# Smaller units, one sum bank per step and a last tile in portions, in a sparse graph-attention kernel

### What does this kernel compute?

```python
def gnn(inp, adj, W1, b1, a1, a2, b2):
    h = inp @ W1 + b1
    e = leaky_relu((h @ a1)[:, None] + (h @ a2)[None, :] + b2, 0.2)
    attention = softmax(where(adj > 0, e, -1e12), axis=1)
    return elu(attention @ h)

def reference(x, adj, W1, b1, a1, a2, b2):
    h = maximum(layernorm(x), 0.0)
    return x + gnn(h, adj, W1, b1, a1, a2, b2)      # x: 8192 x 256 float32
```

### What does the change do?

- Units are 8, then eleven of 4, four of 2 and four of 1 tile. A one-tile unit has a shortlist of 24 from one step; its eight parts are merged.
- The column parts of a unit stand side by side, (j * split + part), so a step's four chunks all belong to that step: its sums go to bank k % 2 alone, and the column numbers and the maxima are done for each step instead of for pairs. In the unit of 8 a chunk is two row blocks of 1024 columns; elsewhere one row block of 2048 columns as before.
- tile_steps has other constants and follows the ring of rows.
- In a step VectorE makes the logits first, then finishes a tile, then shortens and lists the step before, then makes weights, then takes the maxima, then places indices. TensorE weighs a tile at the end of its step, instead of behind the second chunk of the next one. ScalarE takes the exponents in the same step.
- The last tile is gathered, given logits and weights and summed in portions of 4, 2 and 2 pairs; all checks but one are made before it.

```diff
-UNIT_TILES = (8,) * 5 + (4,) * 4 + (2,) * 4
+UNIT_TILES = (8,) + (4,) * 11 + (2,) * 4 + (1,) * 4
-GATHER_STEPS = 0.8
+TABLE_STEPS = 9.0
+GATHER_STEPS = 0.82
+INDEX_LAG = 2.25
+ROWS_LAG = 0.05
+SUMS_LAG = 1.5
+LAST_CUTS = ((0, 4), (4, 6), (6, 8))
...
     def columns(self, j, part):
-        return (part * self.n + j) * PIECE
-
-    def chunk(self, j, c):
-
-        e = j % 2 * CHUNKS + c
-        part = e // self.n
-        return e % self.n, self.columns(j - j % 2, part), part
+        return (j * self.split + part) * PIECE
+
+    def chunk(self, c):
+
+        if self.n == OCTET:
+            return 2 * c, 0
+        return c % self.n, 2 * (c // self.n)
...
-    steps, free = [], 0.0
+    steps, summed, free = [], [], TABLE_STEPS
     for u in units:
-        ready = u.final + 2.6
-        for _ in range(u.n):
-            free = max(free, ready) + GATHER_STEPS
-            steps.append(int(free + 0.2))
-            if u.final == STEPS - 1:
-                steps[-1] = max(STEPS, steps[-1])
-    for t in range(2, len(steps)):
-        steps[t] = max(steps[t], steps[t - 2] + 1)
+        for t in range(u.tile0, u.tile0 + u.n):
+            free = max(free, u.final + INDEX_LAG, summed[t - RING] if t >= RING else 0.0) + GATHER_STEPS
+            step = math.ceil(free + ROWS_LAG)
+            if t >= 2:
+                step = max(step, steps[t - 2] + 1)
+            if u.final == STEPS - 1 or step >= STEPS:
+                step = max(step, STEPS, steps[t - 1] + 1)
+            steps.append(step)
+            summed.append(step + SUMS_LAG)
     return steps
...
+    def cuts(t):
+
+        if t < last_tile:
+            return [(t + 1, 0, PAIRS)]
+        return [(t + 1 + n, lo, hi) for n, (lo, hi) in enumerate(LAST_CUTS)]
...
                 for h in range(2):
+                    if u.n == OCTET:
+                        rows, lhs, ends = slice(0, P), scaled[:, block + h, :], block + h == u.n - 1
+                    elif u.n > 1:
+                        rows = slice((part + h) * u.groups, (part + h + 1) * u.groups)
+                        lhs, ends = scaled[:, block, 0:u.groups], block == u.n - 1
+                    else:
+
+                        rows = slice(part * u.groups, (part + 2) * u.groups)
+                        lhs, ends = scaled[:, h, 0:2 * u.groups], h == 1
                     for s in range(PIECE // SUB):
                         cols = slice(s * SUB, (s + 1) * SUB)
-                        last = nc.tensor.matmul(sums[h][rows, cols], scaled[:, at, 0:u.groups],
-                                                signs[:, n % SIGN_RING, h, cols], start=False, stop=(at == u.n - 1))
+                        last = nc.tensor.matmul(sums[k % 2][rows, cols], lhs, signs[:, n % SIGN_RING, h, cols],
+                                                start=False, stop=ends)
...
-                if k < STEPS and k % 2 == 0:
-                    for h in range(2):
-                        number_columns(k + h, unit_of_step[k])
+                if k < STEPS:
+                    number_columns(k, unit_of_step[k])
...
-                    if c == 1:
-                        for t in tiles(k - 1):
-                            weigh(t)
-                if k == STEPS:
-                    turn_slots(len(units) - 1)
...
+                if k - 1 in number:
+                    turn_slots(number[k - 1])
+                for t in tiles(k):
+                    weigh(t)
...
-                dve.wait_ge(packs_done, (k | 1) * CHUNKS + CHUNKS)
+                dve.wait_ge(packs_done, (k + 1) * CHUNKS)
...
-            for k in range(last_step + 1):
+            for k in range(STEPS):
                 for t in tiles(k):
-                    make_logits(t)
+                    make_logits(t, t + 1, 0, PAIRS)
+                for t in tiles(k - 2):
+                    finish(t)
+                if k >= 1:
+                    list_step(k - 1, listing)
+                if k == HEAD:
+                    begin_scores(setup)
+                for t in tiles(k):
+                    make_weights(t, t + 1, 0, PAIRS)
                 if k < HEAD:
                     for c in range(CHUNKS):
                         project_beside(k * CHUNKS + c)
-                elif k < STEPS and k % 2 == 1:
-                    for of in (k - 1, k):
-                        take_top(of, unit_of_step[of])
+                else:
+                    take_top(k, unit_of_step[k])
...
+            for k in range(STEPS + 1, last_step + 1):
+                for t in tiles(k - 1):
+                    invert(t)
+                if last_tile in tiles(k):
+                    check_all(setup)
+                if last_tile in tiles(k - 1):
+                    check_last(setup)
+                for t in tiles(k):
+                    for n, lo, hi in cuts(t):
+                        make_logits(t, n, lo, hi)
+                        make_weights(t, n, lo, hi)
```

More of the change, by code:

```diff
@@ L1 @@
+import math
 import numpy as np
@@ L131, in gat_kernel, with shortlists_of, short, shortlists_to @@
         tiles_at.setdefault(k, []).append(t)
-    last_step = step_of[-1] + 4
+    last_tile, last_step = TILES - 1, step_of[-1] + 2
     def tiles(k):
         return tiles_at.get(k, [])
+    def shortlists_of(u):
+        return max(1, u.n // 2)
+    def short(u):
+        return SHORT if u.n > 1 else SHORT_ALONE
+    def shortlists_to(i):
+        return sum(shortlists_of(v) for v in units[:i + 1])
+    def cuts(t):
+        if t < last_tile:
+            return [(t + 1, 0, PAIRS)]
+        return [(t + 1 + n, lo, hi) for n, (lo, hi) in enumerate(LAST_CUTS)]
     with ctx:
@@ L235, in gat_kernel @@
         rows_in = [sem(f"rows_in{i}") for i in range(RING)]
+        last_rows_in = [sem(f"last_rows_in{i}") for i in range(len(LAST_CUTS))]
         apart_ready = sem("apart_ready")
@@ L450, in _ @@
             pool.wait_ge(attend_ready, 1)
-            for i, u in enumerate(units):
-                pool.wait_ge(index_ready, i + 1)
+            for n, u in enumerate(units):
+                pool.wait_ge(index_ready, n + 1)
                 for t in range(u.tile0, u.tile0 + u.n):
@@ L456, in _ @@
                         pool.wait_ge(pv_done, t - RING + 1)
[L457 to L461, removed]
+                    for i, (_, lo, hi) in enumerate(cuts(t)):
+                        landed = rows_in[t % RING] if t < last_tile else last_rows_in[i]
+                        for q in range(lo, hi):
+                            pool.indirect_dma_start(
+                                out=gathered[:, t % RING, q, 0:ROW], out_offset=None, in_=table,
+                                in_offset=bass.IndirectOffsetOnAxis(ap=index[:, t * PAIRS + q:t * PAIRS + q + 1], axis=0),
+                                bounds_check=N - 1, oob_is_err=False).then_inc(landed, 16)
             pool.wait_ge(checks_ready, 1)
@@ L526, in _ @@
                         rectify_beside(k * CHUNKS + c)
-                    if c == 0:
-                        for t in tiles(k - 1):
+                    if c == 1:
+                        if k > STEPS:
+                            for t in tiles(k - 1):
+                                normalise(t)
+                        for t in tiles(k):
                             exponents(t)
-                    if c == 1:
+                    if c == 2:
+                        if k <= STEPS:
+                            for t in tiles(k - 1):
+                                normalise(t)
                         for t in tiles(k - 2):
-                            normalise(t)
-                    if c == 2:
-                        for t in tiles(k - 3):
                             store(t)
@@ L622, in weigh @@
                 q = t % 2
-                pe.wait_ge(weights_ready, GROUP_COLS * (t + 1))
                 if t >= 2:
                     pe.wait_ge(acts_done, t - 1)
-                for i in range(PAIRS):
-                    last = nc.tensor.matmul(out_ps[q], weights[:, q, i, :], gathered[:, t % RING, i, :],
-                                            start=(i == 0), stop=(i == PAIRS - 1))
+                for n, lo, hi in cuts(t):
+                    pe.wait_ge(weights_ready, GROUP_COLS * n)
+                    for i in range(lo, hi):
+                        last = nc.tensor.matmul(out_ps[q], weights[:, q, i, :], gathered[:, t % RING, i, :],
+                                                start=(i == 0), stop=(i == PAIRS - 1))
                 last.then_inc(pv_done, 1)
@@ L646, in _ @@
                             turn(k * CHUNKS + c + 2)
[L647 to L657, removed]
-                            weigh(t)
-                if k == STEPS:
-                    turn_slots(len(units) - 1)
-                for t in tiles(k + 1):
-                    if t % OCTET == 0 and t > 0:
-                        spread_s1(t // OCTET)
+                    if c == 0:
+                        if k == HEAD:
+                            pe.wait_ge(h_read, BATCHES)
```

(81 more changed lines are left out.)

121 lines of the change are left out of this document (78 added, 43 removed).

### What does the profiler show before the change?

The page is one execution under the profiler, slowest core; times in us unless marked ns, Lnnn a source line. Parts: engine busy times, 40 slices in busy tenths (PEclk is TensorE's granted clock), DMA queues, the critical chain, the costliest instruction groups (busy, mean ns, idle before and its releaser), DMA issues.

```text
span 929.3 us, 10284 instructions
## 1 busy us (share of the span) xinstructions
PE 671.5 (72%) x2654; PEld 398.0 (43%) x2654; DVE 510.0 (55%) x2272; ACT 593.9 (64%) x498; POOL 548.1 (59%) x557
## 2 busy tenths in 40 slices
PE   1688788557768858777876778768778687777674
PEld 0456556124434534343533544335344445344363
DVE  7666775722474446533564156465655375766652
ACT  0556558766667766866777677677668577566411
POOL 2111112277737773777557772777777777777762
PEclk9999999778797979887977898799989897889777
DMA  8899999999999999999999999999999999999321
GB/s 304 310 378 345 353 364 343 410 399 402 359 394 400 401 402 406 409 400 401 405 410 402 401 378 417 401 401 375 405 390 388 402 382 404 380 403 359 111 68 47
DMA packets 82570, 337.11 MB, mean 363 GB/s; under 512 B 16438, under 2 KB 37498, under 8 KB 49744
## 3 DMA queue, kind: packets, MB, share of 16 engines
q1 hardware_dynamic: 46160, 277.50, 76.4%
q0 software_dynamic: 27136, 50.57, 15.3%
q10 hardware_dynamic: 9216, 8.39, 2.6%
HBM read 344.85 MB, written 16.81 MB: 389 GB/s over the span
## 4 chain that ended last, share of the span: by engine, by line
PE 26%; POOL 20%; DVE 19%; issue 18%; DMA 9%; ACT 6%; POOLq 1%; ACTq 0%; DVEq 0%
POOL gathered L458 20%; PE ps L627 12%; PE ps L587 9%; DVE winners L765 6%; ACT signs L475 6%; DMA adj_sb<-adj 5%; DMA gathered<-table,index 4%; PE ps L565 3%; DVE stats L676 2%; DVE remaining L775 2%; DVE shortlists L772 1%; DVE gathered L704 1%; DVE slots L772 1%; DVE exp_out L864 1%; POOLq L458 1%
## 5 line engine op out<-in xcount | busy, mean ns | idle before, releaser
L458 POOL DMA_INDIRECT gathered<-table,index x512 | 516.8, 1009 | 222.6 <-issue 153.5
L475 ACT ACTIVATE signs<-adj_sb,below 128x2048 bf16<-128x2048 int32 x256 | 505.0, 1997 | 90.5 <-DMA adj_sb<-adj 86.7
L587 PE MATMUL ps<-signs,scaled 128*128 128x512 bf16 (+2 forms) x1024 | 285.7, 426 | 93.2 <-ACT signs L475 93.2
L627 PE MATMUL ps<-gathered,weights 128*128 128x258 f32 x1024 | 268.5, 422 | 12.5 <-DVE weights L847 12.4
L627 PEld LDWEIGHTS ps<-gathered,weights 128*128 128x128 f32 x1024 | 217.2, 215 | 69.0 <-DVE weights L847 17.9
L587 PEld LDWEIGHTS ps<-signs,scaled 128*128 128x128 bf16 (+2 forms) x1024 | 102.0, 109 | 245.1 <-ACT signs L475 121.1
L765 DVE MAX8 winners<-ps 128x8 f32<-128x128 f32 x512 | 104.4, 279 | 93.4 <-PE ps L587 93.3
L576 PE MATMUL ps<-column,column_lhs 128*128 128x512 bf16 x128 | 49.2, 476 | 102.3 <-DVE winners L765 98.0
L828 DVE TENSOR_TENSOR logits<-s_spread,gathered 128x64 f32<-128x64 f32 x64 | 14.1, 221 | 183.8 <-DMA gathered<-table,index 183.6
L446 POOL DMA_DIRECT2D table<-gathered x32 | 23.5, 735 | 119.1 <-DVE s_cols L708 119.1
L510 ACT ACTIVATE relu_out<-ps,recip 128x256 f32<-128x256 f32 x64 | 29.9, 468 | 94.4 <-DVE recip L857 94.3
(11 more groups left out here) (96 smaller groups left out, 396.5 us busy)
## 6 DMA issues: line engine op xcount, KB each, us to landing
adj_sb<-adj SPq DMA_DIRECT2D x256, 1024.0 KB, 12.5
table<-gathered POOLq DMA_DIRECT2D x32, 257.0 KB, 8.1
x_sb<-x SPq DMA_DIRECT2D x16, 512.0 KB, 10.0
gathered<-table,index POOLq DMA_INDIRECT x512, 6.1
out<-result ACTq DMA_DIRECT2D x64, 128.0 KB
w_ext<-L_gnn_W SPq DMA_DIRECT2D x1, 256.0 KB, 3.8
bound<-L_gnn_a SPq DMA_DIRECT2D x2, 128.0 KB, 6.5
w_ext<-L_gnn_b SPq DMA_DIRECT2D x1, 128.0 KB, 3.9
```

The lines of the kernel that those rows point to most:

```text
L458: pool.indirect_dma_start(out=gathered[:, t % RING, q, 0:ROW], out_offset=None, in_=table, in_offset=bass.IndirectOffsetOnAxis(ap=index[:, ...
L475: nc.scalar.activation(signs[:, n % SIGN_RING, :, :], adj_sb[:, n % ADJ_RING, :, :], ACT.Sign, bias=below[:, :]).then_inc(signs_done, 1)
L587: last = nc.tensor.matmul(sums[h][rows, cols], scaled[:, at, 0:u.groups], signs[:, n % SIGN_RING, h, cols], start=False, stop=(at == u.n - 1))
L627: last = nc.tensor.matmul(out_ps[q], weights[:, q, i, :], gathered[:, t % RING, i, :], start=(i == 0), stop=(i == PAIRS - 1))
```

### What were the times without the change?

| | before |
|---|---|
| median of 3 runs | 934.2 us (924.73 to 935.04) |
| profiled execution, its own time | 931.1 us |
| its span in the trace | 929.3 us |
| mean granted TensorE clock | 0.876 |
| TensorE busy | 671.5 us (72%) |
| ScalarE busy | 593.9 us (64%) |
| GpSimd busy | 548.1 us (59%) |
| VectorE busy | 510.0 us (55%) |
| DMA | 337.11 MB, mean 363 GB/s |
| chain that ended last | PE 26%, POOL 20%, DVE 19%, issue 18%, DMA 9%, ACT 6% |

### Faster or slower?

Slower: a run takes 1.0% more time than it did.

| | before | after |
|---|---|---|
| median | 933.12 us (924.73 to 935.04, 4 runs) | 938.91 us (937.99 to 940.17, 4 runs) |
| ratio | | 1.0103 (95%: 1.0074 to 1.0132) |
| span of the profiled execution | 929.3 us | 936.9 us |
| mean granted TensorE clock | 0.876 | 0.800 |
| TensorE busy | 671.5 us | 612.0 us |

The change made the kernel 1.0% slower by the ratio over the runs (the two medians alone are 0.6% apart) where I had forecast 2% faster. The last five rows of the table say where to look: the gathers begin 11 us earlier, end 2 us later, and what follows them has grown by 5.6 us, although the last tile was cut in portions to shorten just that.

A forecast was written before the change was run, and what follows sets the result against it. The DMA-bound stream and GpSimd's gathers were taken as limits, the end set by gathers left after the stream. 934.2 - 12 (gathers) - 4.6 (portions) - 1 (checks) - 4 (banks) + 1 (merging): about 913 us, range 898 to 930.

The forecast's parts named there:

- the forecast's savings of 20.6 us: Whole kernel: 12 us from earlier last gathers, 4.6 from portions, 1 from early checks, 4 from alternating banks, less 1 for merging.
- the later bound: End of the gathers: last gathers wait for tile 59's sums to free row buffers, ending at 898 us, 12 us saved.
- the faster stream: Adjacency stream: less TensorE waiting on VectorE gains 0 to 10 us, taken as 4, since full DMA lets little through.
- the merge: Last chain: merging eight parts costs some 1 us.
- Weighing in portions: After the last gather: two of eight pairs are left for the end, 6.1 us becomes 1.5, saving 4.6.
- the early checks: Kernel's end: making checks early gives about 1 us.
- The two bounds: End of the gathers: GpSimd's remaining 16 tiles give near 895 us; the ring of row buffers gives 898 us.
- GpSimd's backlog: Gathers: from 139 us before the stream ends, 16 tiles take 166 us, ending near 895 us.
- the sums of tile 59: Row-buffer ring: they come about 20 us after the stream's last sums at 868 us; 10.4 us more gives 898.
- Alternating the sum banks: Stream: takes away much of TensorE's 98 us of waits on VectorE; gains 0 to 10 us, taken as 4.
- The slower side that I had named: Stream: late-freed rows block VectorE, stalling most steps half to one microsecond; ends near 955 us; chance of slower 0.06.

### Why was the prediction wrong?

**Main cause.** The forecast was 913 us (898 to 930); measured were 938.9 us, 1.0% slower than before. Behind the last indices five tiles are still to be weighed, before the change and after it. In the steps of the stream the changed VectorE makes logits first, but behind the stream its order is another (the last lines of the diff): the reciprocal of a tile, and on ScalarE its two normalising activations, stand ahead of the next tile's logits or exponents. So TensorE stands still between weighings, 2.1 us each time and 3.5 before the last: they started at 897.1, 904.5, 910.3, 917.9 and 925.1 us, for 3.7 to 6.6 us of work each. Before, four of the five were through at 910.1 us, while the gathers still ran to 911.5, and the last started at 915.5. The first of the five also started 5.6 us later than before, since the last indices came 8.1 us later (896.6 us); that alone would have been made good, as the kernel with the order turned shows, whose last indices came at 894.9 us. With only this order turned, the next tile first, the kernel took 924.5 us, 14.4 us less and 0.6% faster than before.

**Where the miss lies.** Counted on the spans, the forecast's savings of 20.6 us would have given 908.7 us; it was 936.9, 28.2 more. 11.2 of them lie behind the end of the last gather: that stretch was to shrink by 5.6 us (17.8 before) and grew by 5.6. The other 17.0 lie ahead of it: the last gather was to end 15 us earlier, by the later bound, the faster stream and the merge together, and ended 2.0 later.

**Weighing in portions saves 4.6 us at the end, the early checks 1.** The path is what failed here. This step took the last tile's rows for what comes last. They had landed at 915.1 us, when tile 61 was still being weighed; the last tile's logits were made at 923.5, all portions were there, and its weighing took the full 6.6 us. The early checks stood on the path themselves, 1.65 us between the reciprocal of tile 62 and the last logits. With the order turned, the last weighing ended 4.5 us behind the last gather, 10.1 before the change, and the rest took 6.0 us instead of 7.6: 5.7 us by the portions and 1.7 by the checks. The savings were there, even larger than put, but locked.

**The last gathers end at 898 us.** They ended at 913.5 (the forecast read the start of the last gather, 910.5, as the end before; it ended at 911.5, so the miss is 1 us less). The two bounds were named rightly, GpSimd's backlog and the sums of tile 59, and the second held, but its terms were mis-sized. The stream's last sums were taken for 868 us; they ended at 877.9. The sums of tile 59 were put 20 us behind that and ended 24.5 behind it (902.4): the last indices came 18.7 us behind the last sums (896.6), and the weighing of 5.3 us, with weights made only behind the indices, came on top.

**The eight parts of a one-tile unit were counted as 1 us of merging.** That is what the last list costs more, 6.1 us over 192 values instead of 5.1 over 128. What was left out is that there is such a list in every one of the last steps, tied by TensorE's program to the step's weighing: list, turning of the slots, weighing, merge, next list, 14.1 to 15.5 us a turn where the stream had one step in 12.9. With the four joined to two of two tiles (and the order turned) the kernel took 917.0 us instead of 924.5; the last indices came 12 us earlier, and the last gather, though of sixteen instead of eight, ended at 906.0 instead of 912.4 us. Two attempts to cut the loop by order alone left or closed another one: weights ahead of the lists gave 937.9 us, the same as the change within the noise, and with the weighing ahead of the turning as well, on top of the turned order, it was 929.8 instead of 924.5. The Trainium skill, page "TensorE: Matmul & The Clock Gate", section "Step-by-step: what each phase is for", states that TensorE's matmuls stay in program order; the traces agree, with merges starting the moment a weighing ends (887.23 behind 882.10 + 5.13).

**Alternating the sum banks lets the stream gain 0 to 10 us, taken as 4.** TensorE's 98 us of waits for maxima did go, but no gain of the stream can be seen from it. The first gather came 11 us earlier, and 8.6 of these were there at the first sign activation already (18.1 us instead of 26.7), for which ScalarE waits less for VectorE's first statistics; this is read from the traces and not isolated. The eight steps of the head took 129.7 us, before 129.3, and from there to the last sign activation it was 728.9 us instead of 714.8, so that the stream ended 6 us later. With the exponents in a step's second quarter ScalarE stands before logits whose rows have not landed, 144.9 us instead of 71.6, and meanwhile takes no signs; with the exponents put behind the fourth chunk the kernel took 933.4 us, 5.5 less, and the stream behind the head 723.3. The last four steps, where the one-tile units are, took 60.6 us (55.1 before); without those units, and with the order turned, 54.2. The slower side that I had named, a VectorE blocked on rows, was near this, but the engine that blocks the stream is ScalarE, and it cost 5.5 us and not 20.

**Not the mean clock.** The mean granted clock fell from 0.876 to 0.80, and the mean weighing matmul grew from 422 to 462 ns, which looks like a cause. But the kernels that took 933, 925 and 917 us ran at 0.798, 0.801 and 0.793. What the clock did in the tail is another matter: turning the order took 9.0 us of idle time from the last five weighings and made them 4.2 us shorter, at a granted clock of 0.90 there instead of 0.81. Against the kernel before, whose last five took 23.2 us and those of the change 24.7, it can be some 1.5 us, an estimate from these two figures.

**What held.** That the ends of index, gather and stream and the order behind them set the time and not any share of busy time; and that fewer gathers behind the last indices shorten that stretch (from the last indices to the end of the last gather 16.9 us, 23.0 before). That smaller units keep GpSimd nearer to the stream held only in part: 22 gathers were left when the last sign activation ended, 29 before, but that end came 6 us later, and GpSimd's wait for indices was 62.6 us, 60.5 before. The earlier first gather is not their doing, since the first unit is of 8 in both kernels. The 917.0 us with the order turned and without one-tile units lie near the 913 of the forecast, but by luck: it is another kernel, and its last gather ended at 906.0 us and not at 898. What stays open: how much of the 14.4 us is VectorE's order, ScalarE's or the checks', since they were turned together; what the one-tile units cost with the order left as it was; and whether the later exponents would add their 5.5 us to the 917.0. None of these has a measured time.

### What carries over to other kernels?

Before a saving behind the last transfer is counted, list what each in-order engine still has in its program at that point: a tail step is saved only if the work of the tiles before it is done by then, and the consumer's next input (logits, exponents, weights) should stand ahead of the producer's leftovers (reciprocals, normalising, checks). A smaller last unit pays only if its fixed work fits in a step of the stream; here, with the order turned, four one-tile units with a list of 6.1 us in every step cost more than the 10.4 us of gathers they took off the end. And when a loop over several engines is suspected, write down all its edges, the position of every instruction in each program among them, before one edge is moved.

### What did the runs show of the hardware?

TensorE needed much less time for the same sums: busy for the sign matmuls 190.3 us after, 285.7 us before, with a mean of one that did not fall (450 and 426 ns). The trace after has twelve matmuls of 64 output partitions in one run:

```profile
686.74 1.49 PE L634 MATMUL ps<-signs,scaled 128*64 128x512 bf16 x12
```

They start in pairs, 0.01 us apart within a pair and 0.22 us from pair to pair, the two column parts of a chunk now going to different halves of the output partitions; before, matmuls start 0.22 us apart, one by one, those of 128 output partitions and those of 64 (at 304.7 and at 686.6 us). The Trainium skill, page "TensorE: Matmul & The Clock Gate", section "Part 3: Packing small matmuls — row/col tiling", says that matmuls in different column groups of the array run at once; the trace agrees, at two for the time of one. No gain of time can be seen from it here: TensorE waited 198.0 us for signs, before 93.2. It was busy for 65% of the span instead of 72%, and the granted clock, a mean over stretches at 1.2 and 2.4 GHz, was 0.800 instead of 0.876.

In the unit of 8 the stream now comes in runs of 4 KB instead of 8 KB (packets under 8 KB 57,936, before 49,744). No loss can be seen: the windows of the first 150 us moved 340, 370 and 376 GB/s, before 311, 361 and 345, and the eight steps of the head took 129.7 us, before 129.3.
